# Three delays of the chain beside the attention, shortened by one slot each

### What is the reference?

```python
x = x + attention(_gn(x))        # 4 heads of 32, softmax over 1024 keys, projection, bias
x = x + 0.5 * (conv3x3(sign(g), sign(w1)) - conv(products of 3 signs))   # g = _gn(x)
x = x + conv3x3(sign(_gn(x)), 0.5 * (sign(w2a) + sign(w2b))) * alpha
x = x + mamba(_gn(x))

def mamba(x):                    # per image, along the 1024 points
    xs = layernorm over channels * ln_g + ln_b
    xin, z = split(xs @ W_in)
    xc = silu(causal 4-tap convolution(xin) + conv_b)
    dt_low, B, C = split(xc @ W_x)
    dt = softplus(dt_low @ W_dt + b_dt)
    h = exp(dt * A) * h + dt * B * xc        # 256 channels x 16 states, step by step
    y = sum over states(h * C) + xc * D_skip
    return (y * silu(z)) @ W_out
```

### What does the change do?

The list of hops gets a delay of 1 instead of 2 at three places: ahead of the second convolution's first half, `("l2", 0)`; ahead of the mean of the Mamba layer's group norm, `mean`; and ahead of the input projection's first quarter, `("in", 0, 0)`. No operation is added or taken away. The hop `("l2", 0)` moves from slot 4 to slot 3, `mean` from 7 to 5, `("in", 0, 0)` from 14 to 11, `bc_parts` from 30 to 27 and `("step", 1)` from 32 to 29. `C_SLOT` is 33 before and after, and the number of slots is 37 before and after.

```diff
--- before.py
+++ after.py
@@ -230,9 +230,9 @@
 
 
         hops = [
-            ("l1_mean", 0), ("l1_products", 0), (("l1", 0), 0), (("l1", 1), 1), ("l2_mean", 1), (("l2", 0), 2), (("l2", 1), 1),
-            ("mean", 2), ("var", 1), ("xs", 1), (("centred", 0), 0), (("centred", 1), 1), (("ln_var", 0), 1),
-            (("ln_var", 1), 1), ("ln_out", 0), (("in", 0, 0), 2), (("in", 0, 1), 0), (("tap", 0, 0), 0), (("in", 1, 0), 1),
+            ("l1_mean", 0), ("l1_products", 0), (("l1", 0), 0), (("l1", 1), 1), ("l2_mean", 1), (("l2", 0), 1), (("l2", 1), 1),
+            ("mean", 1), ("var", 1), ("xs", 1), (("centred", 0), 0), (("centred", 1), 1), (("ln_var", 0), 1),
+            (("ln_var", 1), 1), ("ln_out", 0), (("in", 0, 0), 1), (("in", 0, 1), 0), (("tap", 0, 0), 0), (("in", 1, 0), 1),
             (("tap", 0, 1), 0), (("in", 1, 1), 1), (("tap", 0, 2), 0), (("in", 2, 0), 1), (("tap", 0, 3), 0),
             (("tap", 1, 0), 0), (("in", 2, 1), 1), (("tap", 1, 1), 0), (("in", 3, 0), 2), (("tap", 1, 2), 0), (("in", 3, 1), 0),
             (("tap", 1, 3), 1), ("silu", 0), (("dbl", 0, 0), 1), (("dbl", 0, 1), 0), (("dbl", 1, 0), 0), (("dbl", 1, 1), 1),
```

### Where does the old version spend its time?

How to read it: one execution, slowest core, us unless ns; L and a number is a source line. 1 busy time by engine, 2 the same in 40 slices (tenths; PEclk the granted TensorE clock), 3 DMA queues, 4 the chain that set the end, 5 groups by cost and what they waited for, 6 DMA issues and landing times.

```text
span 1026.0 us, 14171 instructions
## 1 busy us (share of the span) xinstructions
PE 786.2 (77%) x4767; PEld 365.0 (36%) x4796; DVE 776.4 (76%) x854; ACT 613.0 (60%) x979; POOL 398.2 (39%) x212
## 2 busy tenths in 40 slices
PE   4799978998656779899656678998857678717686
PEld 2466545655211215564411113655522112201111
DVE  0455545778788985596798896576979998789897
ACT  4678737788655535768764453778864453255452
POOL 0000000001588950000197891000167795029995
PEclk9599999999888999999988899999988889759989
DMA  4005300001910430000650080000280000064000
GB/s 205 21 32 130 68 21 2 2 1 42 329 61 31 115 82 22 2 1 1 234 197 16 31 180 21 1 2 1 80 330 2 1 0 21 0 225 184 1 0 20
DMA packets 24891, 69.66 MB, mean 68 GB/s; under 512 B 2416, under 2 KB 7024, under 8 KB 24560
## 3 DMA queue, kind: packets, MB, share of 16 engines
q1 hardware_dynamic: 24816, 68.71, 20.3%
HBM read 53.50 MB, written 15.20 MB: 67 GB/s over the span
## 4 chain that ended last, share of the span: by engine, by line
PE 39%; DVE 22%; issue 17%; POOL 11%; ACT 6%; DMA 2%; SPq 1%; DVEq 1%; POOLq 0%; ACTq 0%
PE bank L858 7%; POOL probs L515 7%; DVE conv_from L1341 6%; PE bank L998 5%; PE bank L869 5%; PE bank L836 4%; DVE neg_max L1148 3%; POOL t_buf L501 3%; PE bank L921 3%; DVE pre L1341 2%; PE bank L840 2%; PE bank L939 2%; PE bank L839 2%; DVE t_buf L1314 2%; PE bank L947 2%
## 5 line engine op out<-in xcount | busy, mean ns | idle before, releaser
L695 ACT ACTIVATE bank<-shared,minus_a 128x512 f32<-128x512 f32 x256 | 174.6, 690 | 169.0 <-DVE conv_from L1341 103.6
L998 PE MATMUL bank<-probs,par 128*32 128x512 f32 x512 | 215.5, 647 | 45.5 <-POOL probs L515 44.2
L1148 DVE TENSOR_REDUCE neg_max<-bank 128x1 f32<-128x1024 f32 x128 | 155.9, 1221 | 75.3 <-PE bank L836 47.5
L601 ACT ACTIVATE shared<-bank 128x512 f32<-128x512 f32 x256 | 139.6, 598 | 69.6 <-PE bank L858 69.0
L515 POOL TENSOR_TENSOR probs<-conv_from,c_rep 128x1024 f32<-128x1024 f32 x84 | 169.0, 2014 | 29.4 <-DVE conv_from L1341 20.9
L526 POOL TENSOR_TENSOR u<-dt,xc 128x1024 f32<-128x1024 f32 x4 | 10.8, 2696 | 429.9 <-DVE dt L1297 429.9
L612 ACT ACTIVATE probs<-bank,neg_max 128x1024 f32<-128x1024 f32 x128 | 143.8, 1124 | 43.6 <-DVE neg_max L1148 41.7
L501 POOL TENSOR_TENSOR t_buf<-b_copy,shared 128x1024 f32<-128x1024 f32 x64 | 127.8, 1997 | 63.5 <-ACT b_copy L681 49.4
L858 PE MATMUL bank<-par,probs 128*128 128x128 f32 x1024 | 141.5, 283 | 9.0 <-ACT shared L601 8.7
L858 PEld LDWEIGHTS bank<-par,probs 128*128 128x128 f32 x1024 | 120.6, 145 | 59.9 <-issue 22.6
L1341 DVE TENSOR_TENSOR_SCAN conv_from<-bank,conv_from,t_buf 128x512 f32<-128x512 f32 x88 | 112.6, 1280 | 5.2 <-DVE conv_from L1341 0.5
(11 more groups left out here) (176 smaller groups left out, 924.4 us busy)
## 6 DMA issues: line engine op xcount, KB each, us to landing
shared<-scan_dram SPq DMA_DIRECT2D x64, 512.0 KB, 7.2
shared<-parts_dram SPq DMA_DIRECT2D x48, 256.0 KB, 8.9
parts_dram<-bc_work SPq DMA_DIRECT2D x12, 384.0 KB, 2.6
scan_dram<-dt SPq DMA_DIRECT2D x8, 512.0 KB, 4.6
scan_dram<-u SPq DMA_DIRECT2D x8, 512.0 KB, 5.0
shared<-raw_dram SPq DMA_DIRECT2D x1, 3392.0 KB, 13.9
x_in<-x_dram SPq DMA_DIRECT2D x4, 512.0 KB, 5.6
out_dram<-u SPq DMA_DIRECT2D x4, 512.0 KB, 2.7
```

The source lines that it names most:

```text
L601: act.activation(probs_t[:, c % 2, h, 4 * g:4 * g + 4, :].rearrange("p c n -> p (c n)"), turn[:, g, :], ACT.Copy).then_inc(turn_taken.sem, 1)
L695: act.activation(decay[(2 * n + m) % 3], replica[:, hf, 0, t, m * HALF:(m + 1) * HALF], ACT.Exp, scale=minus_a[:, tile * QUADS + q:tile * ...
L998: last = pe.matmul(y_acc[m][t * 32:(t + 1) * 32, :], sum_states, weighted[:, n % 3, m * HALF:(m + 1) * HALF], start=False, stop=(q == QUAD ...
L1148: dve.tensor_reduce(neg_max[:, s:s + 1], flat(scores[s % 2]), AX.X, ALU.max, negate=True).then_inc(max_ready.sem, 1)
```

### How fast was the old version?

| what | value |
|---|---|
| median of 3 runs | 1029.51 us (1028.69 to 1033.73) |
| profiled execution: time, span | 1027.84 us, 1026.0 us |
| TensorE matmul busy | 786.2 us (77%) |
| VectorE busy | 776.4 us (76%) |
| ScalarE busy | 613.0 us (60%) |
| GpSimd busy | 398.2 us (39%) |
| chain that ended last | PE 39%, DVE 22%, issue 17%, POOL 11%, ACT 6% |

### What happened to the run time?

Change in run time: +2.7%.

The changed kernel took 1055.10 us (median of 4 runs, 1054.92 to 1057.17), the kernel before 1029.10 us beside it (median of 4 runs). The ratio is 1.0267, with a 95% interval from 1.0238 to 1.0295: 26 us slower. The profiled execution took 1057.17 us.

What follows compares the result with a forecast made beforehand. The prediction took TensorE, VectorE and ScalarE to wait for one another by turns; 3.2 us lost less about 1 us regained gave 2.2 us for each of three images, 6.6 us, so 1036 us, range 1026 to 1044 us.

Steps and rivals of the forecast that it cites:

- B and C sooner start nothing sooner: At the attention's end: C is spread only when the last exponential is done and `C_SLOT` stays 33, so earlier slots save little.
- The bared waits: TensorE idle ahead of the second convolution, about 0.8 us, and ahead of the input projection, 2.4 us; one at `mean` cancels.
- the 0.8 us: At the second convolution: TensorE, starting the next slot's scores at 153.04, would stand until the signs are done at 153.80.
- the bared wait and a better-placed sum over keys: At `mean`: the two were expected to cancel, with no net loss there.
- The balance of 3.2 us: Loss per image from the second convolution, `mean` and the input projection, before about 1 us comes back.
- 2.4 us an image: Ahead of the input projection: with one plain slot of an estimated 1.95 us, TensorE idles 2.4 us awaiting the scaled LayerNorm.
- about 1 us comes back, since the slots pushed behind meet taps where VectorE sets the pace: At the taps: pushed slots return about 1 us of the 3.2 us, leaving 2.2 us lost for each image.
- the price of each delay: Per image: about 0.8 us at the second convolution, cancelling effects at `mean`, 2.4 us at the input projection.

### Why was the prediction wrong?

The forecast was 1036 us, with a range up to 1044; the kernel took 1055.1 us against 1029.1. Slower was right, the size was not.

The main cause of the measured loss is a change of places: it and the lower clock that came with it took 15.6 us, and the slots moved from the front of the chain to its end took 12.3 us more than they gave back (27.8 us in all in the profiled executions). TensorE sums over the keys of a chunk in every fourth slot, about 2.2 us of work with its transpose. In the kernel before, three of these sums fall under work of the chain on other engines: one beside VectorE's scaling of the LayerNorm, one beside ScalarE's SiLU, one beside VectorE's softplus. With the hops three slots earlier, the sums fall elsewhere, and one stands ahead of a dt matmul that the chain waits for: VectorE waited 2.84 us for that matmul behind a sum of 1.95 us, where it had waited 0.70 us. From the input projection to `bc_parts` the same 16 slots took 201.7 us for the three images instead of 186.2. With the sums moved one slot later in the changed kernel, every hop of that stretch meets them as before; the stretch took 186.2 us again and the kernel 1036.9 us, 10.5 us over the kernel before instead of 26.0 (some 2.4 us of the gain came in the first attention, where no hop runs). The same move in the kernel before, with no delay touched, made it slower, 1044.7 us against 1026.4, with 212.7 us in the stretch.

- "B and C sooner start nothing sooner" held: the spread of C still waited for the attention's last exponential. More than that, `bc_parts` was not even sooner (between 1.39 us sooner and 1.07 us later), because the chain lost on its way what it had won in front.
- The bared waits were sized well where they were named: the second convolution began at 153.86, as against the 153.80 forecast, and the idle time ahead of the input projection was 2.33 us for 2.4 forecast. (The 153.04 from which the 0.8 us were counted is the start of the slot's second score matmul; the first has no record there. At 0.22 us from one to the next, an estimate from the rows beside it, the scores began near 152.8 and the loss was nearer 1.0 us.) At the mean of the Mamba layer's group norm the forecast had the bared wait and a better-placed sum over keys cancel, and in the first image TensorE's waits did: 0.36 us more ahead of the mean and 0.52 us more ahead of the next step on it, the LayerNorm's centring, against 1.08 us less ahead of the variance. The balance of 3.2 us an image, 9.6 us in all, compares with the 12.3 us that the front and the end of the chain cost together. The split was not met, so that the sum came as near is in part luck: with the delay ahead of the input projection alone shortened, front and end lost 4.7 us, where 2.4 us an image make 7.2, and with the other two shortened 8.7 us, where 0.8 us an image make 2.4.
- The step that failed is "about 1 us comes back, since the slots pushed behind meet taps where VectorE sets the pace". Nothing came back; the stretch of the taps and the softplus lost 5.2 us an image (15.56 / 3), and in it VectorE waited for TensorE, 1.40 us at the taps and 2.84 us at dt in the first image. I had looked at the sums over keys at two hops (`mean` and the input projection) and taken the rest of the list as moved without loss. A move by three slots changes the place of each later hop in a pattern of four slots.
- The forecast added the price of each delay. With the delay ahead of the input projection alone shortened, the kernel took 1056.9 us, as much as with all three. At the front and the end the prices nearly add (4.7 and 8.7 us, 12.3 together); in the stretch between they don't (26.4 and 18.0 us, 15.6 together), as the place in the pattern of four slots sets it.

What stays open is how the 15.6 us split between the order itself and the lower clock that came with it. In the image whose clock was equal before and after (0.97) the stretch lost 2.7 us; in the other two it lost 6.6 and 6.2 us, at 0.90 and 0.95 instead of 0.97 and 1.00. In the kernel before with only the sums moved, one image lost 5.9 us at a clock of 0.98 against 0.97. So the order costs time by itself. An estimate bounds the rest: the part of the clock that was not granted, times the length of the stretch, makes 12.2 us for the three images of the changed kernel and 3.8 us for the kernel before, so the lower clock can have cost at most 8.5 us and the order at least 7. In two images the clock fell right behind the bared wait ahead of the input projection; from there to the SiLU these lost 3.9 and 3.6 us, and the third one 1.1. Moving the sums one slot later also shortened this wait, to 0.93 us, so it does not tell the two apart. With the three slots given back behind the input projection's first quarters the wait and the fall behind it stayed, and from the SiLU to `bc_parts` the images took 104.5 us, where they took 106.1 before and 113.2 in the changed kernel: there the loss was gone with the old places alone, while the wait stayed. No run took the clock apart from the waits.

### What carries over to other kernels?

Where a chain of dependent steps is woven into a periodic schedule on in-order engines, a step's delay does two things: it covers that step's latency, and it sets where every later step meets the periodic heavy work. So move the heavy work with the chain, or compare all the places in the period: here one slot more, and one, two or three slots less, all cost 1.4% or more, and moving the sums with the chain brought the loss from 26.0 us down to 10.5. And ask of a chain that shall end sooner whether anything starts with it: here the scan's start hung on the attention's end, and the slots taken out of the chain stood behind it with nothing of the chain beside them.

### What was not expected of the hardware?

A short wait of TensorE was followed by a much longer time at the lower clock. Windows of the changed kernel, first image, at the input projection:

```profile
183.00:186.00 3.00, 1.12 (x2) 0.30 (x2) 2.96 (x4) 0.61 (x3) 0.00 (x0) 0.99 0.00 0
186.00:192.00 6.00, 4.93 (x13) 2.70 (x14) 3.54 (x6) 1.39 (x3) 0.00 (x0) 0.50 0.00 0
192.00:195.00 3.00, 3.00 (x14) 1.89 (x13) 1.84 (x6) 2.03 (x4) 0.00 (x0) 0.87 0.01 3
```

TensorE was busy for 1.12 us of the first 3 us. Then the granted clock was 0.50 for 6 us, though TensorE was busy for 4.93 us of them, and a pair of matmuls of the input projection took 2.08 us in it, where the pair just ahead had taken 1.12 us. In the kernel before, no such stretch lies at that place. All three images had this wait ahead of the input projection (6.9 us for the three, 2.3 the longest), but in the second the clock stayed at 1.00 there, and that of the whole stretch was 0.97, as in the kernel before. With the three slots given back behind the input projection's first quarters, the clock was 0.50 behind the same wait in all three images. So the wait alone doesn't settle whether the clock falls. The Trainium skill, page "TensorE: Matmul & The Clock Gate", section "Part 1: The HAM clock gate", states that the gate which follows the engine's activity grants one of two levels, 1.2 or 2.4 GHz, and none between; the trace agrees, with 0.50 in this stretch and 0.99 ahead of it, and 0.87 only in a window that holds the change.
